# exp(k) written twice by ScalarE: the high half of the gram's weights no longer cast on VectorE

## The chip, the cores and the metric

The kernel runs on one core of a Trainium2 chip. Time is device time in microseconds (us), from the first to the last instruction of one execution; several executions are timed and their median is given. The engines are TensorE (PE), VectorE (DVE), ScalarE (ACT), GpSimd (POOL) and SyncE (SP, which issues the DMAs). They run their own instruction streams and meet only at semaphores.

## The reference, cut to what matters

Two batches of 2048 tokens of width 512, 16 heads of 32 columns, linear attention with a softmax of k over the tokens:

```python
xn = _layernorm(x, norm_scale, norm_bias)
q = xn @ Wq + bq
k = xn @ Wk + bk
v = xn @ Wv + bv
k = jnp.where(mask, -jnp.inf, k)
...
q = jax.nn.softmax(q, axis=-1)
k = jax.nn.softmax(k, axis=2)
attn = jnp.einsum('bhse,bhsd->bhed', k, v)
y = jnp.einsum('bhtd,bhed->bhte', q, attn)
...
emb_out = jax.nn.silu(emb) @ film_emb_W + film_emb_b
scale, shift = jnp.split(emb_out, 2, axis=-1)
h = _layernorm(y, film_norm_scale, film_norm_bias) * (1.0 + scale[:, None, :]) + shift[:, None, :]
h = jax.nn.silu(h) @ film_out_W + film_out_b
return x + h
```

## The kernel before, in words

Each batch is 16 tiles of 128 tokens by 512 columns. There are three stages per batch. **Stage 1** normalizes x to z, transposes it and projects k and q; k is kept whole in `k32`, z in `z32`. **Stage 2, the gram**, is where the change is: it sums exp(k) transposed times z over the 16 tiles in four PSUM banks (`gram`), together with the column sums of exp(k) in `colbuf`; from the sum the attention matrix is made. **Stage 3** multiplies q with it, normalizes, applies film and silu, projects and adds x.

The products are made in float32r from two halves of each operand: a high half (a copy in that type) and a low half (the value less its high half). `three` issues high times high, high times low, low times high, so a gram of one tile is 12 matmuls of 128x512: four column blocks by three.

No scheduler orders this kernel. Every engine's order is the order in which its block calls small functions, and the loops run two tiles per turn, because the operand tiles have two slots (`u` = tile number modulo 2). `n0` is 0 in batch 0 and 16 in batch 1. In the gram stage, for tile i:

- VectorE: `k_shift(i)` subtracts the column maximum in PSUM from k and signals `ks_ready`. `ek_split(i)` waits for `ek_ready` and for `g_done` of tile i-2, whose slot it overwrites, casts exp(k) into `ek_h` (L887, signals `ekh_s`) and subtracts that from exp(k) into `ek_l` (L889, signals `ekl_ready`). It runs two tiles behind `k_shift`.
- ScalarE: `exp_k(i)` waits for `ks_ready` and writes exp(k) in place in `k32` (L558, `ek_ready`). `z_high(i)` waits for `g_done` of tile i-2 and writes `z_h` (L562, `zh_ready`). ScalarE calls `exp_k(i)` ahead of `z_high(i)`. Between the first tiles it also has pieces left over from stage 1, `eT_keep` (L500, a copy of a transposed q tile out of PSUM, `te_kept`) and `exp_q` (L495).
- GpSimd: `z_low(i)` waits for `zh_ready` and writes `z_l` (L390, `zl_ready`); then `sum_ek(i)` adds exp(k) of the tile to `colbuf` (L396, `acc_s`).
- TensorE: `gram(i, u)` waits for `ekl_ready` and `zl_ready` and signals `g_done`. Between the grams of tiles 3 and 4 and of tiles 5 and 6 stand the two last transposes of q, `transpose_e` of tiles 14 and 15.

In batch 0 only, tiles 6 to 13 carry **the film work**, one chunk c = 0 to 7 of the film weights per tile: SyncE loads the chunk (`wf_in`) after `film_low` of c-2, ScalarE's `film_high(c, u)` (L570, two activations; waits for `film_mm`, the end of the film matmuls of c-1) and VectorE's `film_low(c, u)` (L894, L896 and a tiny cast L898 into `emb_now`) split it, and TensorE's `film_rows(c, u)` (L1222, L1224, four matmuls) follows `gram(c + 6)`. On VectorE one turn is `ek_split(c+6)`, `k_shift(c+8)`, `film_low(c)`; on ScalarE it is `film_high(c)`, then `exp_k(c+7)` and `z_high(c+7)`.

Of the kernel before, what the change touches and what calls it, by code (L numbers as in the profile page):

```python
# [24 lines left out]
ACT = mybir.ActivationFunctionType  # L25
# [9 lines left out]
def cond_block(nc, x, emb, mask, ns, nb, wq, bq, wk, bk, wv, bv, wf, bf, fs, fb, wo, bo, out):  # L35
# [13 lines left out]
    with ExitStack() as ctx:  # L49
        def sb(name, shape, dt=F32):  # L50
            return ctx.enter_context(nc.sbuf_tensor(name, shape, dt))

        def sem(name):
            return ctx.enter_context(nc.semaphore(name))
# [7 lines left out]
        k32 = sb("k32", [P, TILES, D])  # L62
# [5 lines left out]
        ek_h = sb("ek_high", [P, 2, D], F32R)  # L68
# [59 lines left out]
        def y_bank(u):  # L128
# [25 lines left out]
        ks_ready, ek_ready, ekh_s, ekl_ready, zh_ready, zl_ready, acc_s, g_done = (  # L154
            sem(n) for n in ("ks_ready", "ek_ready", "ekh_s", "ekl_ready", "zh_ready", "zl_ready", "acc_s", "g_done"))
# [6 lines left out]
        ts_done, silu_ready, sh_ready, sl_ready, o_done, xb_ready, o_ready = (  # L162
            sem(n) for n in ("ts_done", "silu_ready", "sh_ready", "sl_ready", "o_done", "xb_ready", "o_ready"))
# [7 lines left out]
        def need(eng, s, value):  # L171

            if not isinstance(value, int) or value > 0:
                eng.wait_ge(s, value)
# [268 lines left out]
        def _(act):  # L443
            a = nc.scalar
# [34 lines left out]
            for b in range(B):  # L479
                n0 = b * TILES  # L480
# [74 lines left out]

                def exp_k(i, u):
                    act.wait_ge(ks_ready, n0 + i + 1)
                    a.activation(k32[:, i, :], k32[:, i, :], ACT.Exp).then_inc(ek_ready, 1)  # L558

                def z_high(i, u):  # L560
# [16 lines left out]
                for i in range(3):  # L577
                    exp_k(i, i % 2)
                eT_keep(TILES - 3, 1)
                z_high(2, 0)  # L580
                exp_k(3, 1)
                z_high(3, 1)
                exp_q(TILES - 2, 0)
                exp_k(4, 0)
                z_high(4, 0)
                exp_k(5, 1)
# [109 lines left out]
        def _(dve):  # L696
            v = nc.vector
# [83 lines left out]
            for b in range(B):  # L781
                n0 = b * TILES
# [101 lines left out]
                def ek_split(i, u):  # L884
                    dve.wait_ge(ek_ready, n0 + i + 1)
                    need(dve, g_done, n0 + i - 1)
                    v.tensor_copy(ek_h[:, u, :], k32[:, i, :]).then_inc(ekh_s, 1)  # L887
                    dve.wait_ge(ekh_s, n0 + i + 1)
                    v.tensor_tensor(ek_l[:, u, :], k32[:, i, :], ek_h[:, u, :].bitcast(F32),  # L889
                                    ALU.subtract).then_inc(ekl_ready, 1)  # L890
# [13 lines left out]
                if b:  # L904
                    dve.wait_ge(o_done, n0)
                ek_split(0, 0)
                q_add(b, TILES - 2, 0)
                q_add(b, TILES - 1, 1)
                ek_split(1, 1)
                k_shift(2, 0)  # L910
                k_shift(3, 1)
                for i, u in ((2, 0), (3, 1)):

                    tile = TILES - 4 + i
                    dve.wait_ge(q_evac, n0 + tile + 1)
                    q_max(b, tile, u)
                    ek_split(i, u)
                    dve.wait_ge(qmax_s, n0 + tile + 1)
                    v.tensor_tensor(heads(eq[:, tile, :]), heads(eq[:, tile, :]), per_head(qm[:, u, :]),  # L919
                                    ALU.subtract).then_inc(qsub_s, 1)  # L920
                    k_shift(i + 2, u)
# [445 lines left out]
```

## Time and profile before

| what | value |
|---|---|
| median of 3 runs | 544.52 us (541.8 to 545.0) |
| the profiled execution, its span | 544.5 us |
| TensorE busy / VectorE busy | 490.8 us (90%) / 446.6 us (82%) |
| ScalarE busy / GpSimd busy | 252.9 us (46%) / 315.8 us (58%) |
| mean granted TensorE clock | 0.975 of full speed |
| gram of batch 0 (first matmul to last) | 124.29 to about 204 us |
| gram of batch 1 | 395.61 to about 454 us |

The span is the time from the first to the last instruction of the one execution that the profiler recorded. It equals the median within its last digit, so nothing of note lies around it and a sum made in the trace can be set against the median as it is. Matmuls overlap in the pipeline, so TensorE's busy share overstates how full it is; the gaps between the grams say more.

### The profile page before, as it was taken

How to read it: one execution, taken by the hardware profiler on the slowest of the kernel's cores; microseconds unless marked ns; L12 is line 12 of the kernel's file. 1: busy time of each engine (PE TensorE's matmuls, PEld its weight loads, DVE VectorE, ACT ScalarE, POOL GpSimd, SP SyncE). 2: the span in 40 equal slices, each digit the busy share in tenths (PEclk: the TensorE clock that was granted, in tenths of full speed). 3: DMA queues.
4: the chain of work that ended last, by engine and by line, in shares of the span. 5: the costliest groups of instructions: out<-in, count | busy, mean ns of one | idle time of the engine just before them, and what ended most of it. 6: DMA issues, size and time to landing. Idle time of an engine off the chain costs nothing.

```text
span 544.5 us, 8400 instructions
## 1 busy us (share of the span) xinstructions
PE 490.8 (90%) x2416; PEld 389.2 (71%) x2416; DVE 446.6 (82%) x708; ACT 252.9 (46%) x491; POOL 315.8 (58%) x332
## 2 busy tenths in 40 slices
PE   4987999999788689899989999999997899899996
PEld 3766788877555368777768878888765678688775
DVE  5789988879878967899985688888697896799995
ACT  5864333324334434766642333333232443766662
POOL 2477854446545540788883245444475991488883
PEclk9999999999878999999989999999997999899999
DMA  8611111002022310133332111110100000033333
GB/s 258 208 40 40 38 39 39 19 1 77 2 77 77 116 40 1 56 119 116 116 117 78 59 58 39 39 39 20 39 1 1 0 0 1 1 117 116 116 120 112
DMA packets 19393, 34.70 MB, mean 64 GB/s; under 512 B 2572, under 2 KB 2600, under 8 KB 19368
## 3 DMA queue, kind: packets, MB, share of 16 engines
q1 hardware_dynamic: 19352, 34.38, 19.7%
q8 instruction: 13, 0.21, 0.2%
q14 instruction: 12, 0.10, 0.1%
q10 hardware_dynamic: 16, 0.00, 0.0%
HBM read 25.99 MB, written 8.39 MB: 63 GB/s over the span
## 4 chain that ended last, share of the span: by engine, by line
PE 45%; DVE 31%; issue 10%; POOL 8%; ACT 3%; DVEq 2%; DMA 0%; POOLq 0%; ACTq 0%
PE PS L1071 13%; PE PS L1073 12%; PE PS L1072 12%; PE PS L1077 5%; DVE z L1015 4%; DVE bn_parts L1008 4%; DVE z L1004 3%; DVE ek_high L887 3%; DVE ek_low L889 3%; POOL mean_var L410 3%; POOL rstd L412 3%; DVE k L882 1%; DVE zT_low L896 1%; DVE eq L919 1%; DVE mean_var L1010 1%
## 5 line engine op out<-in xcount | busy, mean ns | idle before, releaser
L390 POOL TENSOR_TENSOR z_low<-z,z_high 128x512 fp32r<-128x512 f32 x32 | 49.7, 1555 | 41.4 <-ACT z_high L562 41.4
L1071 PE MATMUL PS<-z_high,ek_high 128*128 128x512 f32 x128 | 56.0, 438 | 16.4 <-DVE ek_low L889 13.9
L681 ACT ACTIVATE z<-PS,filmB,filmA 128x128 f32<-128x128 f32 x128 | 48.1, 456 | 47.5 <-PE PS L1077 46.4
L355 POOL TENSOR_TENSOR exp_q<-exp_q,rq 128x512 f32<-128x512 f32 x28 | 29.4, 1050 | 69.6 <-DVE rq L756 69.6
L1071 PE MATMUL PS<-Wo_high,ek_high 128*128 128x512 f32 x128 | 53.0, 414 | 1.4 <-DVE ek_low L1040 1.0
L1071 PE MATMUL PS<-Wk_high,zT_high 128*128 128x512 f32 x128 | 53.9, 421 | 0.1
L1072 PE MATMUL PS<-z_low,ek_high 128*128 128x512 f32 x128 | 52.9, 413 | 0.0
L1073 PE MATMUL PS<-z_high,ek_low 128*128 128x512 f32 x128 | 52.9, 413 | 0.0
L1071 PE MATMUL PS<-Wq_high,zT_high 128*128 128x512 f32 x128 | 52.8, 413 | 0.0
L495 ACT ACTIVATE exp_q<-eq 128x512 f32<-128x512 f32 (+1 forms) x32 | 20.2, 632 | 68.6 <-PE PS L1077 50.0
L1073 PE MATMUL PS<-Wk_high,zT_low 128*128 128x512 f32 x128 | 51.2, 400 | 0.0
L1072 PE MATMUL PS<-Wk_low,zT_high 128*128 128x512 f32 x128 | 50.9, 398 | 0.0
L1073 PE MATMUL PS<-Wo_high,ek_low 128*128 128x512 f32 x128 | 50.8, 397 | 0.0
L1072 PE MATMUL PS<-Wo_low,ek_high 128*128 128x512 f32 x128 | 50.8, 397 | 0.0
L1073 PE MATMUL PS<-Wq_high,zT_low 128*128 128x512 f32 x128 | 50.3, 393 | 0.0
L1072 PE MATMUL PS<-Wq_low,zT_high 128*128 128x512 f32 x128 | 49.9, 390 | 0.0
L1015 DVE TENSOR_SCALAR z<-z,mean_var,rstd 128x512 f32<-128x512 f32 x32 | 42.5, 1328 | 8.8 <-POOL rstd L412 8.2
L410 POOL TENSOR_TENSOR mean_var<-mean_var,eps_c 128x1 f32<-128x1 f32 x32 | 17.9, 560 | 51.5 <-DVE mean_var L1010 51.5
L1071 PEld LDWEIGHTS PS<-z_high,ek_high 128*128 128x128 f32 x128 | 25.9, 202 | 30.4 <-DVE ek_low L889 21.9
L416 POOL TENSOR_TENSOR ek_low<-z,ek_high 128x512 fp32r<-128x512 f32 x30 | 42.6, 1419 | 5.1 <-ACT ek_high L687 5.0
L396 POOL TENSOR_TENSOR colbuf<-colbuf,k 128x512 f32<-128x512 f32 x28 | 44.2, 1578 | 0.0
L424 POOL TENSOR_TENSOR z<-xs,bo_rows 128x512 f32<-128x512 f32 x32 | 41.7, 1304 | 2.7 <-DMA xs<-in_x 1.5
(150 smaller groups left out, 1321.8 us busy)
## 6 DMA issues: line engine op xcount, KB each, us to landing
xs<-in_x SPq DMA_DIRECT2D x62, 256.0 KB, 2.7
out<-z SPq DMA_DIRECT2D x32, 256.0 KB, 2.0
z<-in_L_cond_film_emb_W SPq DMA_DIRECT2D x8, 256.0 KB, 2.8
k<-in_L_cond_film_emb_W SPq DMA_DIRECT2D x8, 256.0 KB, 3.1
k<-in_L_cond_Wk SPq DMA_DIRECT2D x4, 256.0 KB, 4.4
k<-in_L_cond_Wq SPq DMA_DIRECT2D x4, 256.0 KB, 7.2
eq<-in_L_cond_Wv SPq DMA_DIRECT2D x1, 1024.0 KB, 8.0
eq<-in_L_cond_film_out_W SPq DMA_DIRECT2D x1, 1024.0 KB, 8.3
```

The source lines that it names most:

```text
L355: g.tensor_tensor(heads(es[:, :]), heads(es[:, :]), per_head(rq[:, u, :]), ALU.mult).then_inc(en_ready, 1)
L390: g.tensor_tensor(z_l[:, u, :], z32[:, i, :], z_h[:, u, :].bitcast(F32), ALU.subtract).then_inc(zl_ready, 1)
L396: g.tensor_tensor(colbuf[:, :], colbuf[:, :], k32[:, i, :], ALU.add).then_inc(acc_s, 1)
L410: g.tensor_tensor(mv[:, u, 1:2], mv[:, u, 1:2], eps_c[:, :], ALU.add).then_inc(ve2_s, 1)
L416: g.tensor_tensor(ek_l[:, u, :], s32[:, u, :], ek_h[:, u, :].bitcast(F32), ALU.subtract).then_inc(sl_ready, 1)
L424: g.tensor_tensor(xb[:, u, :], xs[:, u, :], bo_b[:, :], ALU.add).then_inc(xb_ready, 1)
L681: a.activation(s32[:, u, c * P:(c + 1) * P], PS[:, 6, c * P:(c + 1) * P], ACT.Silu, bias=filmB[:, c, b:b + 1], scale=filmA[:, c, b:b + 1]) ...
L1015: v.tensor_scalar(yn[:, u, :], y32[:, u, :], mv[:, u, 0:1], rstd[:, u:u + 1], ALU.subtract, ALU.mult).then_inc(yn_ready, 1)
L1071: nc.tensor.matmul(out_ps, lh, rh, start=start, stop=False)
L1072: nc.tensor.matmul(out_ps, lh, rl, start=False, stop=False)
L1073: return nc.tensor.matmul(out_ps, ll, rh, start=False, stop=stop)
L1077: last = nc.tensor.transpose(PS[:, bank, c * P:(c + 1) * P], src[:, c * P:(c + 1) * P], ident[:, :])
```

## The change

`exp_k` computes the exponential twice: once into the high-half tile `ek_h`, with the signal `ekh_s` that VectorE's cast used to give, and once in place as before. Since it now writes a tile that the gram of two tiles earlier still reads, it takes over the wait for `g_done`, and in batch 1, for the first two tiles, a wait for the last output projection (`o_done`) of batch 0, which reads the same tile. VectorE's cast is gone; the subtraction into `ek_l` follows the two signals directly.

```diff
 def exp_k(i, u):
     act.wait_ge(ks_ready, n0 + i + 1)
+    need(act, g_done, n0 + i - 1)
+    if b and isinstance(i, int) and i < 2:
+        act.wait_ge(o_done, n0)
+    a.activation(ek_h[:, u, :], k32[:, i, :], ACT.Exp).then_inc(ekh_s, 1)
     a.activation(k32[:, i, :], k32[:, i, :], ACT.Exp).then_inc(ek_ready, 1)
...
 def ek_split(i, u):
     dve.wait_ge(ek_ready, n0 + i + 1)
     need(dve, g_done, n0 + i - 1)
-    v.tensor_copy(ek_h[:, u, :], k32[:, i, :]).then_inc(ekh_s, 1)
     dve.wait_ge(ekh_s, n0 + i + 1)
     v.tensor_tensor(ek_l[:, u, :], k32[:, i, :], ek_h[:, u, :].bitcast(F32),
                     ALU.subtract).then_inc(ekl_ready, 1)
```

ScalarE at the start of the gram, before, from the two first `z_high` to that of tile 5 (`k` is `k32`, `eq` the transposed q, `x3` three instructions in a row):

```order
L562 ACTIVATE z_high<-z 128x512 x2
L558 ACTIVATE k<-k 128x512 [waits ks_ready] x3
L500 ACTIVATE eq<-PS 128x512 [waits te_done]
L562 ACTIVATE z_high<-z 128x512 [waits g_done]
L558 ACTIVATE k<-k 128x512 [waits ks_ready]
L562 ACTIVATE z_high<-z 128x512 [waits g_done]
L495 ACTIVATE exp_q<-eq 128x512 [waits te_done,qsub_s]
L558 ACTIVATE k<-k 128x512 [waits ks_ready]
L562 ACTIVATE z_high<-z 128x512 [waits g_done]
```

The same place now, where four lines have been added above and line numbers have moved:

```order
L566 ACTIVATE z_high<-z 128x512 x2
L561 ACTIVATE ek_high<-k 128x512 [waits ks_ready]
L562 ACTIVATE k<-k 128x512
L561 ACTIVATE ek_high<-k 128x512 [waits ks_ready]
L562 ACTIVATE k<-k 128x512
L561 ACTIVATE ek_high<-k 128x512 [waits g_done,ks_ready]
L562 ACTIVATE k<-k 128x512
L500 ACTIVATE eq<-PS 128x512 [waits te_done]
L566 ACTIVATE z_high<-z 128x512 [waits g_done]
L561 ACTIVATE ek_high<-k 128x512 [waits g_done,ks_ready]
L562 ACTIVATE k<-k 128x512
L566 ACTIVATE z_high<-z 128x512 [waits g_done]
```

From tile 2 on, the wait for `g_done` stands two activations ahead of `z_high` of the same tile, and the `eT_keep` of tile 13 (L500) is behind it.

VectorE in the film loop, one tile of the turn, before (the rows `ISA` are address arithmetic, `COPY` is the cast inside a loop):

```order
L887 ISA [waits g_done,ek_ready]
L887 COPY ek_high<-k 128x512
L889 TENSOR_TENSOR ek_low<-k,ek_high 128x512 [waits ekh_s]
L882 ISA
L882 TENSOR_TENSOR k<-k,PS 128x512
L893 ISA
L894 TENSOR_TENSOR zT_low<-z,zT_high 128x512 [waits wf_high]
L896 TENSOR_TENSOR zT_low<-k,zT_high 128x512
```

The same tile of the turn now:

```order
L892 ISA [waits ekh_s,g_done,ek_ready]
L892 TENSOR_TENSOR ek_low<-k,ek_high 128x512
L886 ISA
L886 TENSOR_TENSOR k<-k,PS 128x512
L896 ISA
L897 TENSOR_TENSOR zT_low<-z,zT_high 128x512 [waits wf_high]
L899 TENSOR_TENSOR zT_low<-k,zT_high 128x512
```

One instruction per tile has left VectorE; nothing else changes place there, and GpSimd, TensorE and SyncE keep their orders.

## Rows read from the trace of the kernel before

**Rows 1.** The page, part 4: the chain that ended last, shares of the span by line.
```profile
PE PS L1071 13%; PE PS L1073 12%; PE PS L1072 12%; PE PS L1077 5%; DVE z L1015 4%; DVE bn_parts L1008 4%; DVE z L1004 3%; DVE ek_high L887 3%; DVE ek_low L889 3%; POOL mean_var L410 3%; POOL rstd L412 3%; DVE k L882 1%; DVE zT_low L896 1%; DVE eq L919 1%; DVE mean_var L1010 1%
```

**Rows 2.** Windows over the gram stages: busy us and instructions per engine, granted clock, DMA.
```profile
124.29:155.50 31.21, 23.82 (x100) 17.56 (x97) 27.14 (x37) 11.76 (x21) 18.85 (x13) 0.94 0.16 51
155.50:196.60 41.10, 32.12 (x113) 20.42 (x113) 36.25 (x43) 16.63 (x31) 23.57 (x16) 0.88 0.25 77
196.60:202.41 5.81, 5.81 (x30) 4.94 (x30) 3.45 (x5) 1.71 (x4) 1.09 (x1) 1.00 0.31 90
395.61:425.26 29.65, 23.52 (x95) 17.86 (x94) 25.08 (x35) 11.39 (x20) 18.10 (x13) 0.88 0.00 1
425.26:452.66 27.40, 26.44 (x110) 19.41 (x111) 26.32 (x24) 9.37 (x16) 26.19 (x17) 1.00 0.00 0
```

**Rows 3.** Waits from 121 to 202 us: us in total, times, longest.
```profile
PE PS L1071 <- DVE ek_low L889: 10.6, 7, 2.4
```

**Rows 4.** One source line: the cast, all 32, duration in ns min/median/max.
```profile
L887 DVE CAST ek_high<-k x32: 410/428/1524, 122.8 to 447.2; 128x512 fp32r<-128x512 f32 x16, 128x512 fp32r x16
```

**Rows 5.** VectorE in the film loop of batch 0, in order of time: start, us, what.
```profile
187.20 0.17 DVE L898 CAST emb_now<-emb_high_low 128x8 fp32r x1
187.27 1.52 DVE L887 CAST ek_high<-k 128x512 fp32r x1
188.83 1.64 DVE L889 TENSOR_TENSOR ek_low<-k,ek_high 128x512 fp32r<-128x512 f32 x1
...
193.29 1.24 DVE L898 CAST emb_now<-emb_high_low 128x8 fp32r x1
```

**Rows 6.** GpSimd in the same stretch.
```profile
187.18 1.33 POOL L390 TENSOR_TENSOR z_low<-z,z_high 128x512 fp32r<-128x512 f32 x1 [3.74 <-ACT z_high L562]
188.47 1.45 POOL L396 TENSOR_TENSOR colbuf<-colbuf,k 128x512 f32<-128x512 f32 x1
191.00 1.82 POOL L390 TENSOR_TENSOR z_low<-z,z_high 128x512 fp32r<-128x512 f32 x1 [1.07 <-ACT z_high L562]
```

**Rows 7.** ScalarE in the same stretch.
```profile
188.63 0.63 ACT L570 ACTIVATE zT_high<-z 128x512 fp32r<-128x512 f32 x1 [1.63 <-PE PS L1224]
...
190.20 0.61 ACT L562 ACTIVATE z_high<-z 128x512 fp32r<-128x512 f32 x1
```

**Rows 8.** TensorE in the same stretch.
```profile
190.52 0.51 PE L1071 MATMUL PS<-z_high,ek_high 128*128 128x512 f32 x1 [1.93 <-DVE ek_low L889]
...
193.16 0.39 PE L1073 MATMUL PS<-z_high,ek_low 128*128 128x512 f32 x1
```

**Rows 9.** First four tiles of batch 0, ScalarE.
```profile
127.82 0.63 ACT L562 ACTIVATE z_high<-z 128x512 fp32r<-128x512 f32 x1
```

**Rows 10.** Tiles 2 to 4 of batch 0, VectorE.
```profile
138.49 1.48 DVE L887 CAST ek_high<-k 128x512 fp32r<-128x512 f32 x1
```

**Rows 11.** Tiles 2 to 4 of batch 0, TensorE.
```profile
130.31 0.47 PE L1071 MATMUL PS<-z_high,ek_high 128*128 128x512 f32 x1 [0.29 <-POOL z_low L390]
...
141.70 0.79 PE L1071 MATMUL PS<-z_high,ek_high 128*128 128x512 f32 x1 [2.42 <-DVE ek_low L889]
```

**Rows 12.** VectorE late in batch 1.
```profile
435.16 0.92 DVE L887 CAST ek_high<-k 128x512 fp32r x1
```

**Rows 13.** GpSimd late in batch 1.
```profile
435.76 1.46 POOL L390 TENSOR_TENSOR z_low<-z,z_high 128x512 fp32r<-128x512 f32 x1
437.19 1.74 POOL L396 TENSOR_TENSOR colbuf<-colbuf,k 128x512 f32<-128x512 f32 x1
```

**Rows 14.** TensorE late in batch 1.
```profile
434.70 0.50 PE L1071 MATMUL PS<-z_high,ek_high 128*128 128x512 f32 x1
...
437.82 0.50 PE L1071 MATMUL PS<-z_high,ek_high 128*128 128x512 f32 x1
```

**Rows 15.** Instruction groups: busy us, mean ns | idle before, releaser.
```profile
L558 ACT ACTIVATE k<-k 128x512 f32<-128x512 f32 (+1 forms) x32 | 20.0, 626 | 28.3 <-DVE k L882 28.1
...
L894 DVE TENSOR_TENSOR zT_low<-z,zT_high 128x512 fp32r<-128x512 f32 x8 | 5.5, 685 | 7.6 <-ACT zT_high L570 7.6
```

## The prediction

> **What bounds the kernel now.** I read the chain of waits first, then the gram stages in time windows, then the waits and the order of time inside them. In the chain the cast and the subtraction behind it hold 3% of the span each, behind the matmuls [rows 1]; the change can touch only the two gram stages, so the rest of the 544.5 us is taken as it is. In the windows the reader is to compare span and TensorE's need [rows 2]: the two last tiles of batch 0 take 5.81 us with TensorE busy throughout, so a tile needs about 2.75 us of matmuls. The first seven tiles (0 to 6, up to the start of tile 7) take 31.21 and 29.65 us, the film loop (tiles 7 to 13 up to the start of 14) 41.10 us, that is 5.87 per tile with 3.9 of matmuls in it, and the late tiles of batch 1 3.12 each (434.70 to 437.82 [rows 14]), in a window in which VectorE and GpSimd are both full [rows 2]. In batch 0 TensorE waits ahead of a gram for `ek_low` almost alone [rows 3]. So VectorE's two instructions, or what delays them, set the pace.
>
> What delays them stands in the order of time. The cast takes 0.41 us at its shortest and 1.52 at its longest [rows 4]. In the film loop the cast of 1.52 starts at 187.27, while GpSimd has been in `z_low` since 187.18; it ends 0.3 us after that one does. The subtraction starts at 188.83, while GpSimd is in `sum_ek` since 188.47, and ends 0.5 us after it [rows 5, 6]. A cast of only 8 columns takes 0.17 us in one tile and 1.24 in another, where GpSimd is busy [rows 5]. A tiny instruction would not be stretched so far if the two shared a rate: the one that comes second waits until the other's instruction has ended, and they alternate. An instruction of VectorE with PSUM as one operand (`k_shift`) shows no such wait. The Trainium skill says the same (SBUF — State Buffer, section "Who interferes with whom"): casts and two-input operations of VectorE and every GpSimd instruction take one shared port pair, whole instructions at a time. By a half-rate sharing the cast would cost 2 × 0.41 = 0.82 us everywhere; the row has 1.52, and the trace agrees with the lock.
>
> **The change part by part.**
>
> *Removed: 32 casts on VectorE.* 0.41 us each alone, and each can draw a wait for a whole GpSimd instruction, 1.1 us more. In the loop above the cast stands behind `z_low`, and because it does, the subtraction then stands behind `sum_ek`: one GpSimd instruction each, 187.27 to 190.47. Without the cast the subtraction is ready at 187.3, about when `z_low` asks for the port.
>
> *Added: 32 exponentials on ScalarE,* 0.626 us each [rows 15], 0.52 us from start to start when they stand in a row (188.63 to 190.20 is three such steps [rows 7]). ScalarE is busy less than half of each gram window [rows 2], so its own load costs nothing. What costs is the place. `exp_k` used to run a tile ahead; from tile 2 on it now waits for the gram two tiles back, and `z_high` of the same tile is queued behind it, so `z_high` starts two steps, 1.04 us, later than `g_done` (in the film loop one step, 0.52, later than the film matmuls). GpSimd's `z_low` waits for that, and the gram for `z_low`. Also queued behind the waiting exponential: `eT_keep` of tile 13 after tile 2's, and of tile 15 and the first `film_high` after tile 6's. Nothing on TensorE needs those two copies before the transpose of tile 15, which stands behind the gram of tile 5, so this is taken at nothing; if that cover is gone it costs one step of 0.52 us in each batch.
>
> *First seven tiles, each batch.* `z_high(2)` began at 127.82, right after g_done would have let it [rows 9]; it now begins at about 128.9, and the gram of tile 2 at about 131.25 in place of 130.31 [rows 11]. That is a loss of 0.95. From there VectorE gains: the shifted `z_low(2)` leaves the port free for the pieces of the q softmax, and in front of tile 4 the cast of 1.48 disappears with its wait [rows 10]. Worked forward instruction by instruction with the port alternating, `ek_low(4)` ends at about 138.5 and not just ahead of 141.70, and the gram of tile 4 starts 3.1 us earlier than 141.70 [rows 11]. TensorE's pause of 2.4 us there shrinks to about 1. Up to tile 7 another 2 us go, as the granted clock, which averages 0.94 and 0.88 in these two windows with the present pauses [rows 2], has less reason to fall. In sum −5.2 and −4.9 in the two batches. Two instructions meet within 0.1 us at the port on this way (`z_low(4)` and the q scaling); if it falls the other way one GpSimd instruction, 1.2 us, is lost again. I take −4 each; ends −5.4 and −2.
>
> *Film loop.* After the change the longest way round is ScalarE and GpSimd: from the end of the film matmuls f, four steps of 0.52 (two `film_high`, two exponentials) to the start of `z_high`, 0.61 for it, 0.19 to GpSimd (190.81 to 191.00 [rows 6, 7]), `z_low` 1.33 to 1.82 [rows 6], some 0.15 to TensorE (an estimate between the 0.05 from the end of `ek_low` to 190.52 [rows 5, 8] and the 0.19): f + 4.4 to 4.9. The gram and the four film matmuls, 16 of them 0.23 to 0.24 apart (190.52 to 193.16 is 11 steps) and 0.39 for the last [rows 8], take 3.85 to 4.0 to the next signal. The `film_high` that stands ahead of a tile's `z_high` follows the film matmuls of two tiles earlier, so this is 8.2 to 8.9 us for two tiles, 4.1 to 4.4 per tile, above TensorE's own 3.8. VectorE begins 1.3 after f, two ScalarE steps and a hand-over, and needs two subtractions of 0.69, 0.17 and `ek_low`, of the same form, 0.69 [rows 5, 15]: f + 3.5 at most with the port free, and so it fits. If `film_low` slips past the start of `z_low`, its last piece waits for that and the subtraction for `sum_ek`: one such tile is 5.4, and the next about 4.0, 4.7 on average. I take 4.5: 7 × (5.87 − 4.5) = −9.6; ends −12.4 (4.1) and −7.8 (4.75).
>
> *Tiles 7 to 15 of batch 1.* Now both engines are full: GpSimd's two instructions take 1.46 + 1.74 = 3.20 in a period of 3.13 [rows 13, 14], and the cast's 0.92 [rows 12] lies in VectorE's. The port gets freer, but the way over ScalarE becomes the longest: gram start to its end 3.03 (190.52 to 193.16 and 0.39 [rows 8]), 0.1 to ScalarE, 1.04, 0.61, 0.19, `z_low` 1.33 to 1.46, 0.15: 6.45 to 6.6 for two tiles, 3.2 to 3.3 per tile. 8 × 0.1 = +0.8; ends 0 and +2.6 (with a `z_low` of 1.82). The stage's last two tiles in batch 0 are TensorE-bound now and stay so.
>
> **The sum.** −4 − 9.6 − 4 + 0.8 = −16.8: 544.5 − 16.8 = 527.7 us. With all ends one way −23.2 gives 521, with all the other −9.2 gives 535. Span and median agree, so no correction.
>
> **The rivals.**
>
> *The wait changes hands (no change).* VectorE still meets one GpSimd instruction per tile in the subtraction; only the cast's own 0.45 goes, in the 30 tiles from 2 on and the first ones: −13.5. In return the path of `z_low` costs 0.52 per tile in the 28 tiles from 2 on: +14.6. Result 545.6. For it: late in batch 1 exactly this balance is my own figure. Against it: in the film loop TensorE waits for `ek_low` up to 1.93 us [rows 8], while `z_low` of that tile was over at 188.5, so a later `z_low` has two microseconds of room there. A milder form, half of the walk's gain, would be 536.
>
> *The longer way over ScalarE sets every tile (slower).* The mechanism is the wait for `g_done` now standing ahead of two exponentials and `z_high`. If `z_low` is already as late as `ek_low` in all tiles, each pair pays 1.04 us and VectorE's freed time is worth nothing: 28 × 0.52 = +14.6, 559 us. It decides wherever `z_low` ends less than 1.04 us before the matmuls can start. For it: tile 2 [rows 11], where `z_low` is named as releaser. Against: [rows 3] and the film loop as above.
> The Trainium skill has a rule on this side (Perfetto Trace Analysis, section "Optimizing Scalar/DVE Operations"): an operation that VectorE runs in a performance mode is faster there, and goes to ScalarE only if VectorE is saturated. By it alone the move costs 0.626 − 0.41, some 0.2 us a tile, +6 us or about 551; the waits for the port speak for the exception the rule makes.
>
> *The clock.* If TensorE stays at the lower of its two levels (1.2 GHz) through the film loop, its 16 matmuls take up to twice 3.8 us, 7.6 a tile (an estimate), and the loop loses 12 where I take 9.6 off: 549, still within 1%. Granted clock in the loop is 0.88 now with gaps of 2 us [rows 2]; the gaps shrink, which speaks against it.
>
> **How the numbers follow.** A measurement of this kernel can tell about 1% (5.4 us) from no change. The forecast, 521 to 535, holds 72%; a larger gain 4%; the waits that change hands or the clock 16%, of which 4% lie below 539 as the milder form; the longer way over ScalarE, whole or in part, 8%. That makes faster 0.80, same 0.12, slower 0.08. For 8 times in 10 the range goes from 519 to 541.
>
> **What would show it.** In the changed profile: no cast on `ek_high` from `k`; `ek_low` near 0.7 us in the film loop more often than 1.65; starts of `gram` in the film loop 4.1 to 4.7 apart; tile 4 starting some 14 us after tile 0, not 17.4; tiles 7 to 15 of batch 1 3.2 to 3.3 apart, with `z_low` and no longer `ek_low` as the releaser. Wrong I would be if the film loop stays above 5.4 a tile, or if TensorE's waits for `z_low` add up to what those for `ek_low` were.

## The result and the profile after

The changed kernel takes 524.74 us (median of 4 runs, 524.16 to 525.4) against 543.87 us: a ratio of 0.965, 95% interval 0.962 to 0.968, 19.1 us faster. Run again later beside two further versions it took 524.63 us, ratio 0.966 (0.964 to 0.969). The profiled execution has a span of 523.3 us, 21.2 less than the profiled one before. In every other run here the device time is 1.7 to 1.9 us above the span (525.03 for this one), so the profiled execution of before, with its span of 544.5, took about 546.3 us (an estimate), as much as the slowest timed run of its kernel (546.19); that its span agreed with the median was chance. About 2 us of the 21.2 are therefore the spread of single executions. Stretches that the change does not touch spread as much: from the start to the gram of batch 0, 122.9 to 124.3 us, and from the start of the last gram of batch 0 to the first of batch 1, 194.7 to 196.7 us over all kernels here.

The page of the changed kernel, its span and the chain by line; TensorE's `three` is now L1074 to L1076, the subtraction into `ek_low` is L892:

```profile
span 523.3 us, 8434 instructions
...
PE PS L1074 15%; PE PS L1076 14%; PE PS L1075 14%; PE PS L1080 6%; DVE z L1018 4%; DVE bn_parts L1011 3%; DVE z L1007 3%; POOL mean_var L410 2%; POOL rstd L412 2%; POOL z_low L390 2%; DVE ek_low L892 1%; DVE mean_var L1013 1%; ACT k L562 1%; ACT z_high L566 1%; DVE k L733 1%
```

The cast is gone from the chain, the subtraction's share has fallen from 3% to 1%, and `z_low` (L390) has come in with 2%; compare [rows 1]. The gram stages in windows, the same tiles as in [rows 2] (first seven tiles of batch 0, film loop, first seven tiles of batch 1, tiles 7 to 15 of batch 1):

```profile
123.47:149.21 25.74, 22.54 (x100) 16.59 (x98) 21.87 (x30) 14.41 (x27) 18.16 (x13) 1.00 0.16 53
149.21:179.58 30.37, 27.50 (x113) 17.56 (x113) 19.62 (x34) 19.33 (x37) 19.62 (x15) 1.00 0.35 112
379.06:403.61 24.55, 21.50 (x95) 16.30 (x94) 20.50 (x27) 13.20 (x26) 17.91 (x13) 1.00 0.00 0
403.61:429.70 26.09, 23.78 (x96) 17.40 (x97) 10.57 (x15) 13.77 (x25) 21.48 (x17) 1.00 0.00 1
```

The first column of each is the span. All four granted clocks are 1.00. Set against the kernel before:

| stretch | before | after | difference |
|---|---|---|---|
| first seven tiles, batch 0 | 31.21 | 25.74 | −5.47 |
| film loop, tiles 7 to 13 | 41.10 | 30.37 | −10.73 |
| first seven tiles, batch 1 | 29.65 | 24.55 | −5.10 |
| tiles 7 to 15, batch 1 | 25.10 | 26.09 | +0.99 |

That is −20.3 of the −21.2. The 41.10 is on the long side: two kernels below that leave the film loop's order as it was have 38.9 and 39.1 there, and against these the change gives 8.5 to 8.7 in place of 10.7. What TensorE waits for has turned over. The waits of batch 0's gram, in the columns of [rows 3]:

```profile
PE PS L1074 <- POOL z_low L390: 4.5, 9, 1.1
...
DVE ek_low L892 <- ACT k L562: 2.7, 4, 1.3
```

`z_low` ends TensorE's waits now, and VectorE waits for ScalarE where it used to keep TensorE waiting. The subtraction itself, all 32, duration in ns min/median/max:

```profile
L892 DVE TENSOR_TENSOR ek_low<-k,ek_high x32: 677/693/1772, 122.4 to 427.6; 128x512 fp32r<-128x512 f32 x32
```

Before:

```profile
L889 DVE TENSOR_TENSOR ek_low<-k,ek_high x32: 691/1636/1669, 123.2 to 448.6; 128x512 fp32r<-128x512 f32 x32
```

One tile of the film loop, VectorE first, from the second piece of `film_low` to `k_shift`; the place answers to [rows 5]:

```profile
172.69 0.68 DVE L899 TENSOR_TENSOR zT_low<-k,zT_high 128x512 fp32r<-128x512 f32 x1
173.29 0.16 DVE L901 CAST emb_now<-emb_high_low 128x8 fp32r x1
173.37 0.68 DVE L892 TENSOR_TENSOR ek_low<-k,ek_high 128x512 fp32r<-128x512 f32 x1
173.97 0.68 DVE L886 TENSOR_TENSOR k<-k,PS 128x512 f32 x1
```

GpSimd in the same tile, `z_low` and `sum_ek`; compare [rows 6]:

```profile
173.79 1.41 POOL L390 TENSOR_TENSOR z_low<-z,z_high 128x512 fp32r<-128x512 f32 x1 [1.57 <-ACT z_high L566]
175.16 1.30 POOL L396 TENSOR_TENSOR colbuf<-colbuf,k 128x512 f32<-128x512 f32 x1
```

The subtraction starts at 173.37 and has the port; `z_low` asks at 173.79, a quarter of a microsecond before its end, and takes 1.41, 0.13 more than the shortest `z_low` of this trace (1.28). None of the four VectorE instructions shown is stretched. ScalarE in this tile, one `film_high` piece, the two exponentials and `z_high` (L566), then TensorE's gram of this tile and of the one before:

```profile
170.90 0.63 ACT L574 ACTIVATE zT_high<-z 128x512 fp32r<-128x512 f32 x1 [1.58 <-PE PS L1227]
...
171.96 0.62 ACT L561 ACTIVATE ek_high<-k 128x512 fp32r x1
172.48 0.62 ACT L562 ACTIVATE k<-k  x1
173.00 0.61 ACT L566 ACTIVATE z_high<-z 128x512 fp32r x1
```

```profile
171.11 0.47 PE L1074 MATMUL PS<-z_high,ek_high 128*128 128x512 f32 x1 [0.32 <-POOL z_low L390]
...
175.34 0.47 PE L1074 MATMUL PS<-z_high,ek_high 128*128 128x512 f32 x1 [0.32 <-POOL z_low L390]
```

From 170.90 to 173.00 are the four steps of 0.52 of the prediction, and the tiles are 4.23 apart.

In the first tiles of batch 0, TensorE at tiles 2 and 4; compare [rows 11], where tile 0 started 0.82 us later than here:

```profile
130.34 0.47 PE L1074 MATMUL PS<-z_high,ek_high 128*128 128x512 f32 x1 [1.14 <-POOL z_low L390]
...
137.65 0.50 PE L1074 MATMUL PS<-z_high,ek_high 128*128 128x512 f32 x1 [0.91 <-DVE ek_low L892]
```

Tile 4 starts 14.2 us after tile 0 in place of 17.4. VectorE in front of tile 4, the q scaling and the subtraction, and `z_low(4)` on GpSimd; compare [rows 10]:

```profile
135.21 0.69 DVE L930 TENSOR_TENSOR exp_q<-exp_q,rq 128x512 f32<-128x512 f32 x1
135.82 1.77 DVE L892 TENSOR_TENSOR ek_low<-k,ek_high 128x512 fp32r<-128x512 f32 x1
```

```profile
135.29 1.75 POOL L390 TENSOR_TENSOR z_low<-z,z_high 128x512 fp32r<-128x512 f32 x1 [0.44 <-ACT z_high L566]
```

The q scaling (L930) asks 0.08 us ahead of `z_low(4)` and takes 0.69 us, undisturbed, and the subtraction waits for one GpSimd instruction where cast and subtraction had waited for two.

### The profile page after: what moved, and what is told of

Same layout as the page of the kernel before. It is cut to its first block, busy times and chain, and to the rows that moved or that the text cites. A ratio compares the mean times of both kernels' runs of the same rounds, so it can differ in the third digit from the quotient of the medians.

```text
span 523.3 us, 8434 instructions
## 1 busy us (share of the span) xinstructions
PE 482.3 (92%) x2416; PEld 384.1 (73%) x2416; DVE 406.2 (78%) x676; ACT 267.6 (51%) x523; POOL 309.2 (59%) x332
## 4 chain that ended last, share of the span: by engine, by line
PE 52%; DVE 22%; POOL 10%; issue 8%; ACT 5%; DVEq 1%; DMA 1%; ACTq 0%; POOLq 0%
PE PS L1074 15%; PE PS L1076 14%; PE PS L1075 14%; PE PS L1080 6%; DVE z L1018 4%; DVE bn_parts L1011 3%; DVE z L1007 3%; POOL mean_var L410 2%; POOL rstd L412 2%; POOL z_low L390 2%; DVE ek_low L892 1%; DVE mean_var L1013 1%; ACT k L562 1%; ACT z_high L566 1%; DVE k L733 1%
## 5 line engine op out<-in xcount | busy, mean ns | idle before, releaser
L390 POOL TENSOR_TENSOR z_low<-z,z_high 128x512 fp32r<-128x512 f32 x32 | 48.5, 1518 | 29.2 <-ACT z_high L566 29.2
L1074 PE MATMUL PS<-z_high,ek_high 128*128 128x512 f32 x128 | 52.6, 411 | 10.8 <-POOL z_low L390 9.0
L1074 PE MATMUL PS<-Wo_high,ek_high 128*128 128x512 f32 x128 | 53.4, 417 | 1.4 <-DVE ek_low L1043 1.0
L1074 PE MATMUL PS<-Wk_high,zT_high 128*128 128x512 f32 x128 | 53.7, 420 | 0.1
L1074 PE MATMUL PS<-Wq_high,zT_high 128*128 128x512 f32 x128 | 52.8, 412 | 0.0
L1076 PE MATMUL PS<-Wo_high,ek_low 128*128 128x512 f32 x128 | 51.5, 403 | 0.0
L1076 PE MATMUL PS<-Wk_high,zT_low 128*128 128x512 f32 x128 | 50.8, 397 | 0.0
L1076 PE MATMUL PS<-Wq_high,zT_low 128*128 128x512 f32 x128 | 50.3, 393 | 0.0
L1076 PE MATMUL PS<-z_high,ek_low 128*128 128x512 f32 x128 | 50.1, 392 | 0.0
L1075 PE MATMUL PS<-z_low,ek_high 128*128 128x512 f32 x128 | 50.0, 391 | 0.0
L1018 DVE TENSOR_SCALAR z<-z,mean_var,rstd 128x512 f32<-128x512 f32 x32 | 41.3, 1289 | 8.1 <-POOL rstd L412 7.5
L892 DVE TENSOR_TENSOR ek_low<-k,ek_high 128x512 fp32r<-128x512 f32 x32 | 29.2, 912 | 22.6 <-ACT k L562 22.4
L410 POOL TENSOR_TENSOR mean_var<-mean_var,eps_c 128x1 f32<-128x1 f32 x32 | 16.2, 506 | 47.5 <-DVE mean_var L1013 47.5
L1074 PEld LDWEIGHTS PS<-z_high,ek_high 128*128 128x128 f32 x128 | 24.0, 187 | 25.3 <-issue 18.8
```

The costliest lines, as they stand in the source:

```text
L390: g.tensor_tensor(z_l[:, u, :], z32[:, i, :], z_h[:, u, :].bitcast(F32), ALU.subtract).then_inc(zl_ready, 1)
L410: g.tensor_tensor(mv[:, u, 1:2], mv[:, u, 1:2], eps_c[:, :], ALU.add).then_inc(ve2_s, 1)
L1018: v.tensor_scalar(yn[:, u, :], y32[:, u, :], mv[:, u, 0:1], rstd[:, u:u + 1], ALU.subtract, ALU.mult).then_inc(yn_ready, 1)
L1074: nc.tensor.matmul(out_ps, lh, rh, start=start, stop=False)
L1075: nc.tensor.matmul(out_ps, lh, rl, start=False, stop=False)
L1076: return nc.tensor.matmul(out_ps, ll, rh, start=False, stop=stop)
```

## The experiments

In the table, the stretches as above in us; each kernel was timed against the kernel before on the same chip. The stretches come from the one profiled execution of each kernel, the median from all its runs, and the two need not agree: the profiled execution with the useless cast took 539.54 us, the slowest of its four. Of the edits, only the lines that matter are shown.

| kernel | ratio to before (95%) | median us | first seven, b0 / b1 | film loop | tiles 7 to 15, b1 |
|---|---|---|---|---|---|
| before | 1 | 542.2 to 544.6 | 31.21 / 29.65 | 41.10 | 25.10 |
| changed | 0.965 (0.962 to 0.968) | 524.74 | 25.74 / 24.55 | 30.37 | 26.09 |
| changed, with a useless cast | 0.987 (0.983 to 0.991) | 536.04 | 29.85 / 28.97 | 33.66 | 27.84 |
| changed, with a useless PSUM copy | 0.975 (0.971 to 0.979) | 528.21 | 26.19 / 24.93 | 31.63 | 26.52 |
| before, with the wait alone | 0.997 (0.994 to 1.000) | 541.19 | 30.47 / 29.43 | 38.86 | 25.57 |
| before, with a useless exponential | 0.987 (0.982 to 0.993) | 537.09 | 31.01 / 30.08 | 33.60 | 25.08 |
| the same, behind `z_high` | 1.000 (0.998 to 1.002) | 544.79 | 32.67 / 29.80 | 39.09 | 25.09 |
| changed, `z_high` between | 0.965 (0.962 to 0.968) | 526.05 | 25.76 / 24.53 | 32.52 | 26.13 |
| changed, exponential ahead, late tiles | 0.961 (0.958 to 0.964) | 521.61 | 25.70 / 24.52 | 30.27 | 23.74 |
| the same, all but the film loop | 0.964 (0.960 to 0.967) | 525.61 | 29.12 / 26.28 | 30.31 | 23.72 |
| the same, `z_high` last in the first tiles | 0.965 (0.962 to 0.968) | 523.74 | 26.38 / 25.47 | 30.27 | 23.70 |

**A cast that nobody reads.** `scratch` is a tile that is idle in this stage; the semaphore `scr_s`, whose waits are left out here and below, only orders its writes.

```diff
 def ek_split(i, u):
     dve.wait_ge(ek_ready, n0 + i + 1)
     need(dve, g_done, n0 + i - 1)
+    v.tensor_copy(scratch, k32[:, i, :]).then_inc(scr_s, 1)
     dve.wait_ge(ekh_s, n0 + i + 1)
```

> The changed kernel, with VectorE's cast of exp(k) put back in its old place but written into a tile that nothing reads; ek_low does not depend on it. The wait and the second exponential stay as changed. Theory (the cast costs through the port it shares with GpSimd): the film loop goes from 4.3 back above 5 us a tile and the first seven tiles from 25 back to 28 or more; 533 to 545 us. Rival A (only VectorE's instruction time counts): 32 x 0.42 = 13 us at most, 525 to 538 us, the same as for the PSUM copy of the next run. Rival B (the new order on ScalarE makes the gain, the cast is beside the point): 524 to 526 us.

It gives back 11 of the 19 us in the medians. 536.04 lies inside the theory's range and also inside that of rival A, so the next run has to tell those two apart; rival B is out. In the profiled execution it costs 4.1 and 4.4 in the first seven tiles, 1.8 in the late ones, but only 3.3 in the film loop, where it stays at 4.8 us a tile and the theory wanted over 5. VectorE in front of tile 4 (q scaling, the useless cast, the subtraction):

```profile
135.73 1.60 DVE L936 TENSOR_TENSOR exp_q<-exp_q,rq 128x512 f32<-128x512 f32 x1
137.26 1.50 DVE L896 CAST attnT<-k 128x512 fp32r<-128x512 f32 x1
138.68 0.68 DVE L898 TENSOR_TENSOR ek_low<-k,ek_high 128x512 fp32r<-128x512 f32 x1
```

The cast waits for GpSimd (1.50 us) as it did in [rows 10], and so does the q scaling (1.60).

**An instruction of the same length that needs no port.**

```diff
...
+    v.tensor_copy(scratch[:, 0:256], PS[:, 5, 0:256]).then_inc(scr_s, 1)
     dve.wait_ge(ekh_s, n0 + i + 1)
```

> As the first run, but the useless instruction is a copy of 256 columns out of PSUM, which should take VectorE about as long as an undisturbed cast (0.42 us) without waiting for GpSimd. Theory: VectorE has room for 0.42 us a tile, 524 to 528 us. Rival A: the same as the first run, up to 538 us. Rival B: 524 to 526 us.

The copy, all 32, ns min/median/max:

```profile
L896 DVE CAST attnT<-PS x32: 409/417/425, 122.6 to 428.7; 128x256 fp32r<-128x256 f32 x32
```

It takes what an undisturbed cast takes, and is never stretched. The kernel is 528.21 us, 0.2 above the theory's range and 7.8 us faster than with the cast, against rival A; the first seven tiles pay 0.45 and 0.38 us where the cast had taken 4.1 and 4.4. So there nine tenths of the cost come from the port, not from VectorE's time. In the film loop the copy costs 1.3, where the cast had cost 3.3, and in all 3.5 us, so VectorE's time is not free either.

**The wait alone, and the exponential alone, in the kernel before.** The first:

```diff
 def exp_k(i, u):
     act.wait_ge(ks_ready, n0 + i + 1)
+    need(act, g_done, n0 + i - 1)
     a.activation(k32[:, i, :], k32[:, i, :], ACT.Exp).then_inc(ek_ready, 1)
```

> The kernel before, with only the new wait for g_done ahead of the exponential in exp_k; one exponential, the cast on VectorE. Theory: the film loop is as before (the wait is long over there), z_high is one activation later in the first tiles and late in batch 1, 0 to +0.25 us a tile; 544 to 548 us. Rival B (order): part of the gain shows here, 525 to 538 us.

541.19 us, 0.3% faster, hardly to be told from no change, below the theory's range by 3 us and above rival B's; late tiles +0.47, no gain over 1 us anywhere but 2.2 in the film loop, which moves by about 2 between kernels that should share it (the control below has 39.09). The second:

```diff
     act.wait_ge(ks_ready, n0 + i + 1)
+    a.activation(scratch, k32[:, i, :], ACT.Exp).then_inc(scr_s, 1)
     a.activation(k32[:, i, :], k32[:, i, :], ACT.Exp).then_inc(ek_ready, 1)
```

> The kernel before, with only a second exponential ahead of the one in exp_k, written into a tile that nothing reads; no new wait, the cast on VectorE. Theory: no gain outside the film loop, since exp_k runs a tile ahead. In the film loop z_low starts 0.52 us later and meets the cast at the port within 0.1 us: either the cast now goes first and the loop gains up to 1 us per two tiles (4 us in all), or it stands behind z_low as before; 539 to 547 us. Rival B: 525 to 538 us. Rival C (ScalarE's load counts): 32 x 0.52 = 17 us more, up to 561 us.

A useless instruction makes the kernel 5.8 us faster: 537.09 us, below the theory's range and inside rival B's, which says that the new order on ScalarE makes part of the gain. All of it is in the film loop, 33.60 us, where the theory had at most 4 us to win. Nothing elsewhere, as expected. Rival C, that ScalarE's load counts, is out. Its film loop in one window:

```profile
154.73:188.33 33.60, 28.00 (x112) 17.48 (x112) 32.13 (x43) 20.16 (x39) 20.60 (x15) 1.00 0.30 100
```

Before, in the same tiles, VectorE was busy 36.25 us and the granted clock 0.88 [rows 2]; here it is 32.13 and 1.00. Counted over VectorE's instructions that take the port, the time beyond their undisturbed durations falls from 16.7 us in 16 waits to 12.7 in 13 (in the changed kernel 2.2 in 3), and two rows of matmuls 0.43 us apart in place of 0.23, 21 in all, are gone. What the clock has in it can be read from single tiles of the loop before, here tiles 7, 11 and 12:

```profile
155.50:162.14 6.64, 6.64 (x16) 4.48 (x17) 5.48 (x7) 1.40 (x3) 2.78 (x2) 0.53 0.24 80
179.47:184.58 5.11, 3.98 (x17) 2.46 (x17) 5.08 (x7) 0.30 (x1) 3.48 (x2) 1.00 0.23 59
184.58:190.52 5.94, 4.01 (x17) 2.46 (x16) 5.04 (x7) 4.09 (x8) 2.74 (x2) 1.00 0.35 126
```

With the granted clock at 1.00 two tiles take 11.05 us there, 5.5 each; with the useless exponential, also at 1.00, they take 4.8 each. Seven times the difference is 5.1 of the 7.5 us (an estimate from these two tiles), and that part is not the clock's. At 0.53 tile 7 takes 6.64 where tile 11 takes 5.11, which is 1.5 of the rest.

**The same exponential behind `z_high`.** To see whether it is the load on ScalarE or the shift of `z_low`:

```diff
 def z_high(i, u):
     need(act, g_done, n0 + i - 1)
     a.activation(z_h[:, u, :], z32[:, i, :], ACT.Copy).then_inc(zh_ready, 1)
+    a.activation(scratch, Wh["q"][:, 0, :].bitcast(F32), ACT.Exp).then_inc(scr_s, 1)
```

> The kernel before, with a useless exponential as in the run of the second exponential alone, but behind z_high instead of ahead of it, so z_low is not shifted. Theory now (in the film loop it counts who asks first for the port, the cast or z_low): the film loop stays at 41 us as before, 542 to 545 us. Rival (any second activation on ScalarE does it): the film loop at 33.6 us, 536 to 538 us.

544.79 us, a ratio of 1.000: no gain. The film loop:

```profile
156.51:195.60 39.09, 32.10 (x113) 20.61 (x114) 35.72 (x43) 18.71 (x35) 22.45 (x15) 0.87 0.24 81
```

39.09 us, clock and VectorE as before, 14 waits at the port. The useless exponential helps only where it holds `z_low` back by 0.52 us. Of the 2.0 us to 41.10, 1.3 lie in tile 7, which ran at a granted clock of 0.53 in the trace of before and 0.68 in this one, and 0.7 in tile 13.

**The cast gone, `z_low` not held back.** The changed kernel with `z_high` between the two exponentials in the film loop:

```diff
...
     a.activation(ek_h[:, u, :], k32[:, i, :], ACT.Exp).then_inc(ekh_s, 1)
+    between()    # film loop: z_high(i, u)
     a.activation(k32[:, i, :], k32[:, i, :], ACT.Exp).then_inc(ek_ready, 1)
```

> The changed kernel, with z_high in the film loop (tiles 8 to 13) between the two exponentials, so that z_low asks for the port 0.52 us earlier, as before the change, with the cast gone. Theory: the last piece of film_low meets z_low again, 4.6 to 4.9 us a tile in place of 4.2 to 4.3; film loop 32 to 34 us, 526 to 529 us. Rival (without the cast nothing of VectorE meets z_low): the film loop 30.4 us or less, 525 us or less.

The film loop is 32.52 us and the kernel 526.05, both in the theory's ranges; in the steady part a tile takes 4.5 to 4.6, at the lower edge of the theory's 4.6 to 4.9. GpSimd's `z_low`, then VectorE's last piece of `film_low` and the subtraction, in one tile:

```profile
170.66 1.50 POOL L390 TENSOR_TENSOR z_low<-z,z_high 128x512 fp32r<-128x512 f32 x1 [0.79 <-ACT z_high L567]
```

```profile
170.94 1.25 DVE L902 CAST emb_now<-emb_high_low 128x8 fp32r x1
172.10 0.68 DVE L893 TENSOR_TENSOR ek_low<-k,ek_high 128x512 fp32r<-128x512 f32 x1
```

The 8-column cast asks 0.28 us after `z_low` and takes 1.25 us; in the changed kernel it came first and took 0.16. In the total the 2.2 us are a difference of 1.3 (526.05 against 524.74, measured at different times, so not separated).

**The way over ScalarE, taken back in the late tiles.** Exponential in place ahead and without the wait, `z_high` at once, then the high half as a copy:

```diff
-    exp_k(pair * 2 + u, u)
+    exp_k(pair * 2 + u, u, True)             # in place only, no wait for g_done
+    act.wait_ge(ek_ready, n0 + pair * 2 + u + 1)
     z_high(pair * 2 + u, u)
+    k_high(pair * 2 + u, u)                  # ACT.Copy of k32 into ek_h, ekh_s
```

> The changed kernel, where in the last loop (tiles 8 to 15 of batch 1, 14 and 15 of batch 0) the exponential in place runs a tile ahead again without the wait for g_done, z_high follows at once, and the high half is a copy by ScalarE behind z_high. z_low starts 1.04 us earlier after g_done. Theory (the way over ScalarE bounds these tiles): 2.95 us a tile in place of 3.27, batch 1 tiles 7 to 15 at 23.5 to 24.5 us, 522 to 523.5 us. Rival (the port bounds them): 3.1 a tile, 25 us, 524 us.

> The version with the exponential ahead and z_high first in the last loop, again, beside the changed kernel. Theory (the way over ScalarE bounds late batch 1): 2.4 us below the changed kernel, ratio to before about 0.960. Rival (its lead of the first time was the spread of runs): the same as the changed kernel within 1 us.

521.88 us, and in the repeat 521.61 beside 524.63 for the changed kernel: 3.0 us better (the theory had 2.4), and the fastest version here. The late tiles of batch 1 are 2.96 apart (23.66 and 23.74 us), as the theory had it, where those of the changed kernel alternate between 2.95 and 3.6. ScalarE, `z_high` (L573) first, then the copy and the next exponential:

```profile
414.14 0.64 ACT L573 ACTIVATE z_high<-z 128x512 fp32r x1 [1.32 <-PE PS L1085]
414.68 0.61 ACT L569 ACTIVATE ek_high<-k 128x512 fp32r x1
415.20 0.62 ACT L563 ACTIVATE k<-k  x1
```

GpSimd there, and for comparison GpSimd late in batch 1 of the changed kernel:

```profile
414.95 1.29 POOL L390 TENSOR_TENSOR z_low<-z,z_high 128x512 fp32r<-128x512 f32 x1
416.21 1.74 POOL L396 TENSOR_TENSOR colbuf<-colbuf,k 128x512 f32<-128x512 f32 x1
```

```profile
421.69 1.43 POOL L390 TENSOR_TENSOR z_low<-z,z_high 128x512 fp32r<-128x512 f32 x1 [0.90 <-ACT z_high L566]
423.07 1.29 POOL L396 TENSOR_TENSOR colbuf<-colbuf,k 128x512 f32<-128x512 f32 x1
```

In the first, `z_low` and `sum_ek` follow each other without a gap; in the second `z_low` has waited 0.90 us for `z_high`, as it does in every other tile there.

**The same in the first tiles.** Tiles 2 to 6 in that order too, and then with `z_high` last of the three, half as far forward:

```diff
-exp_k(3, 1)
+exp_k(3, 1, True)
 z_high(3, 1)
+k_high(3, 1)
```

> As the run before, and the tiles 2 to 6 of both batches in the same order too. Theory: the grams of tiles 2 and 6, which wait for z_low, start 0.8 to 1 us earlier; first seven tiles 24 to 25 us in place of 25.7, 519 to 522 us. Rival: the earlier z_low meets the pieces of the q softmax at the port and the seven tiles go back to 27 or more, 526 to 529 us.

> As the last one, and in tiles 2 to 6 of both batches the exponential in place ahead without the wait, then the high half as a copy, then z_high: z_low starts 0.52 us earlier there than in the changed kernel, half of the 1.04 that cost 3.4 and 1.7 us before. Theory (who asks first at the port): z_low(2) now asks within 0.1 us of the q shift of tile 14; if the shift still goes first, the seven tiles gain 0.5 us a batch, 519 to 521 us; if not, they lose 1 to 3 us, 523 to 526 us. Rival (shorter is better, no port): 518 to 520 us.

Here the theory behind the first fell and the loss that its rival foretold came, a little smaller in batch 1 and in the total than the rival had it: 525.61 us, the seven tiles go back to 29.12 and 26.28. The second also loses, 26.38 and 25.47, 523.74 us, inside the range of its theory for the case that the shift does not go first. In the first, GpSimd at tiles 2 and 3, then VectorE's q shift (L937), q scaling (L945) and `ek_low(4)`:

```profile
129.31 1.74 POOL L396 TENSOR_TENSOR colbuf<-colbuf,k 128x512 f32<-128x512 f32 x1
131.01 1.75 POOL L390 TENSOR_TENSOR z_low<-z,z_high 128x512 fp32r<-128x512 f32 x1
```

```profile
129.82 1.77 DVE L937 TENSOR_TENSOR eq<-eq,q_max 128x512 f32<-128x512 f32 x1
...
136.60 1.41 DVE L945 TENSOR_TENSOR exp_q<-exp_q,rq 128x512 f32<-128x512 f32 x1
137.94 1.75 DVE L907 TENSOR_TENSOR ek_low<-k,ek_high 128x512 fp32r<-128x512 f32 x1
```

q shift, q scaling and subtraction each wait for a GpSimd instruction; in the changed kernel the q shift of tile 14 and the q scaling went free. But the first version changes two things: its high half comes behind `z_high`, so `ek_low(2)` starts 4.9 us after tile 0 in place of 4.3 in the changed kernel, which may delay by itself. The second version keeps that (4.4 us). In it, `z_low(2)` on GpSimd and the q shift of tile 14 on VectorE:

```profile
128.20 1.28 POOL L390 TENSOR_TENSOR z_low<-z,z_high 128x512 fp32r<-128x512 f32 x1 [3.52 <-ACT z_high L573]
```

```profile
128.24 1.79 DVE L937 TENSOR_TENSOR eq<-eq,q_max 128x512 f32<-128x512 f32 x1
```

`z_low(2)` asks 0.04 us ahead of the q shift, which takes 1.79 us in place of the 0.69 that it took in the changed kernel, where `z_low(2)` came half a microsecond after it. So the second meets GpSimd at the port though its high half is in time; how much of the 3.4 and 1.7 us of the first comes from the later high half stays open.

The changed kernel itself, run again beside these two:

> The changed kernel again, beside the next two. All theories: ratio to before 0.962 to 0.968.

It took 524.63 us, 0.1 from its first measurement, so the last version's 523.74 is 0.9 better than it and 2.1 worse than the one with the late tiles alone.

## Why the prediction was right, and where a step of it failed

*Size and place.* It put 527.7 us as the sum of four terms. First seven tiles: −4 each was taken, −5.47 and −5.10 came; the −5.2 and −4.9 that it had worked forward instruction by instruction were right, and the 1.2 us taken off for a tie at the port were not needed, since the q scaling went first, by 0.08 us. That much was luck: the prediction had left open which way the tie would fall. Film loop: −9.6 was taken at 4.5 us a tile, −10.7 came at 4.34; from tile 9 on 4.23, inside the worked 4.1 to 4.4. Part of that −10.7 is the slow execution that the prediction took as its base ("Span and median agree, so no correction"): against the loops of 38.9 and 39.1 it is −8.5 to −8.7. Late batch 1: +0.8 against +0.99. The sum of the four is −16.8 against −20.3 in the trace and −19.1 in the medians.

*The port as a lock taken by whole instructions.* Right, and shown by two instructions of the same length: the cast that needs the port costs 4.1 and 4.4 us in the first seven tiles, the copy that does not 0.4. `k_shift`, which has PSUM as one operand, takes 0.67 to 0.69 us in all 32 places before and after. So semaphores are not the only place where engines meet here: the port is another.

*The step that failed: the added exponential.* The prediction booked it as a price, "in the film loop one step, 0.52, later", and gave the gain there to the removed cast. Run alone, the exponential makes the film loop 7.5 us shorter (41.10 to 33.60; 5.5 against the control's 39.09), and behind `z_high`, where it delays nothing, it gains nothing of the kind. The cast removed without the delay gives 8.6 (32.52), both together 10.7. So the two do not add: each by itself takes out part of the meetings at the port (16 waits before, 13 with the exponential alone, 11 with the cast gone and `z_low` early, 3 with both). The prediction had the pieces (it says that without the cast the subtraction is ready when `z_low` asks, that a `film_low` that slips meets it, and for the first tiles that a shifted `z_low(2)` leaves the port free), but not that holding GpSimd back is a gain of its own in the film loop. Of the 7.5, about 5.1 came with the clock at 1.00 on both sides; of the rest 1.5 lie in tile 7, which ran at 0.53 in the trace of before.

*In the first seven tiles the two do not add either.* The exponential alone gives 0.2 and −0.4 there, the cast removed with an early `z_low` and a late high half 2.1 and 3.4, the change as it is 5.5 and 5.1. With the high half in time and `z_low` only 0.5 us earlier it is 4.8 and 4.2.

*The way over ScalarE in the late tiles.* Right: it became the longest, and shortening it takes 2.4 us off there. Two tiles take 6.5 us, as the prediction's 6.45 to 6.6, but not 3.2 to 3.3 each: 2.95 and 3.6 in turn.

*The rivals.* The wait that changes hands, 545.6, is refuted: VectorE's waits in the film loop fall from 16 to 3. The slower one, 559, too; its mechanism costs something only in tile 2 (0.85 us) and late in batch 1 (0.99). The rule of the Trainium skill (Perfetto Trace Analysis, "Optimizing Scalar/DVE Operations") that an operation with a performance mode is faster on VectorE would have given 551; the cast is indeed shorter there, 0.41 against 0.63, and the move still wins by 19 us. VectorE was busy for 36.25 of the 41.10 us of the film loop [rows 2], 16.7 of them waits at the port, so the measurement lies nearer to the rule's exception, a saturated VectorE. The clock did not fall: it is 1.00 in all four windows.

## What to carry to other kernels

Where VectorE and GpSimd share a port, read from the trace who asks first, not only who is busy: an instruction that asks 0.1 us after the other engine pays for nearly all of that engine's instruction, about 1.1 us here. A cast moved to an engine off that port gains its waits, not only its 0.4 us, and in one stage delaying the other engine by half a microsecond gained most of what removing the cast did; for the same reason a shorter way to an operand can lose. After such a move, look for the way that has become the longest, and shorten it only in the stretch where the port is not the limit.

## What the runs showed that was not expected

A useless 0.63 us activation per tile made the kernel 5.8 us faster (ratio 0.987), and the same activation one place later in the program 0. Starting `z_high` half a microsecond earlier in five tiles of each batch made the first seven tiles 0.6 and 0.9 us slower; a whole microsecond earlier, with the high half later, 3.4 and 1.7.
